# A two-layer attention kernel: keys gathered by three transfers per part, ones rows written by GpSimd, fewer loads ahead of the queries

### Which function is being tuned?

```python
x = x + _L0_xattn_ref(_layernorm(x), ctx_1024, mask, ...)    # 4 heads of 64
x = x + _L0_attn_ref(_layernorm(x), ...)                     # gated delta net
x = x + _L0_ffn_ref(_layernorm(x), ...)                      # 8 experts, best one
x = x + _L1_xattn_ref(_layernorm(x), ctx_1024, ...)          # below
x = x + _L1_attn_ref(_layernorm(x), ...)                     # linear attention with decay
x = x + _L1_ffn_ref(_layernorm(x), ...)                      # 8 experts, best two

def _L1_xattn_ref(x_1, x_2, Wq, bq, Wk, bk, Wv, bv):
    q = (x_1 @ Wq.T + bq).reshape(Bt, Tt, N_HEADS, HEAD_DIM).transpose(0, 2, 1, 3)
    k = (x_2 @ Wk.T + bk).reshape(Bt, -1, N_HEADS, HEAD_DIM).transpose(0, 2, 1, 3)
    v = (x_2 @ Wv.T + bv).reshape(Bt, -1, N_HEADS, HEAD_DIM).transpose(0, 2, 1, 3)
    scores = jnp.einsum('bhqd,bhkd->bhqk', q, k) * HEAD_DIM ** (-0.5)
    attn = jax.nn.softmax(scores, axis=-1)
    out = jnp.einsum('bhqk,bhkd->bhqd', attn, v)
    return out.transpose(0, 2, 1, 3).reshape(Bt, Tt, C)
```

### What does the change do?

The order of the six products is changed so that the key terms of a part are 0, 1, 2, then 0, 1, then 0. Each of these three runs is contiguous in `kscr`, so one half of one part takes three transfers (48, 32 and 16 rows) where it took six of 16. The ones rows are written by GpSimd in the expert block (one f32 word whose halves are two bf16 ones), no longer by a transfer. Two parts, not three, are loaded in that block; the third part's keys are issued after the queries' rows, its values after the first rows of the maximum. The weights of the last two steps are issued late in the attention, in its parts 11 and 12 (counted from 0), not before its first part.

```diff
+TWO_ONES = 1.0 + 127.0 / 65536.0
-K_TERM = (0, 1, 0, 1, 2, 0)
-Q_TERM = (0, 0, 1, 1, 0, 2)
+K_TERM = (0, 1, 2, 0, 1, 0)
+Q_TERM = (0, 0, 0, 1, 1, 2)
+K_RUNS = ((0, 3), (3, 2), (5, 1))
...
         def gather(sp, c, half):
-            for j in range(NJ):
-                sp.dma_start(krows[half][j * D1:(j + 1) * D1, c % R1].rearrange("d h m -> d (h m)"),
-                             kscr[half][c, K_TERM[j]].rearrange("(d h) b m -> d (h b m)", d=D1)
+            for j, n in K_RUNS:
+                sp.dma_start(krows[half][j * D1:(j + n) * D1, c % R1].rearrange("r h m -> r (h m)"),
+                             kscr[half][c, 0:n].rearrange("j (d h) b m -> (j d) (h b m)", d=D1)
                              ).then_inc(S(f"krows{half}_{c % R1}"), 16)
...
         def l1_loads(sp):
-            gather(sp, 0, 0)
-            gather(sp, 0, 1)
-            for half in range(2):
-                sp.dma_start(krows[half][KROWS:KONES].rearrange("p s h (r c) -> p (s h r) c", c=P),
-                             onesb[KROWS:KONES].unsqueeze(1).to_broadcast([3, R1 * H1 * HT[half], P])
-                             ).then_inc(S("krows_ones"), 16)
-            fetch_values(sp, 0)
-            for c in range(1, R1):
+            for c in range(2):
                 gather(sp, c, 0)
                 gather(sp, c, 1)
                 fetch_values(sp, c)
...
             pool.memset(run1[:], LOWEST).then_inc(S("run1_lowest"), 1)
+            pool.wait_ge(S("n31_zero"), 1)
+            pool.wait_ge(S("acc1"), 1)
+            pool.wait_ge(S("run1_lowest"), 1)
+            for half in range(2):
+                pool.memset(krows[half][KROWS:KONES].rearrange("p s h m -> p (s h m)").bitcast(F32),
+                            TWO_ONES).then_inc(S("krows_ones"), 1)
+                pool.wait_ge(S("krows_ones"), half + 1)
...
+                def late_weights(sp, part):
+                    if part == 0:
+                        o = (0, 6, 8, 10)
+                        for k, name in enumerate(("L1_attn_Wqkv", "L1_attn_Wout", "L1_attn_Wgate")):
+                            sp.dma_start(lraw[:, o[k]:o[k + 1]], wcols(a[name], o[k + 1] - o[k])).then_inc(S("lraw_in"), 16)
+                    elif part == 1:
+                        sp.dma_start(ew[:], a["L1_ffn_We"].rearrange("e (c p) d -> p (e c) d", p=P)).then_inc(S("moe1ew_in"), 16)
...
                 sp.dma_start(qrows[0:KROWS, 1], qrows[0:KROWS, 0]).then_inc(S("qrows_copy"), 16)
+                gather(sp, 2, 0)
+                gather(sp, 2, 1)
                 rows(0)
-                sp.dma_start(ew[:], a["L1_ffn_We"].rearrange("e (c p) d -> p (e c) d", p=P)).then_inc(S("moe1ew_in"), 16)
-                for k, name in enumerate(("L1_attn_Wqkv", "L1_attn_Wout", "L1_attn_Wgate")):
-                    o = (0, 6, 8, 10)
-                    sp.dma_start(lraw[:, o[k]:o[k + 1]], wcols(a[name], o[k + 1] - o[k])).then_inc(S("lraw_in"), 16)
-
+                fetch_values(sp, 2)
                 for c in range(NCH):
...
                         gather(sp, c + 3, 0)
+                    else:
+                        late_weights(sp, c + 3 - NCH)
...
-                            pe.wait_ge(S(f"krows{half}_{r}"), 16 * NJ * (c // R1 + 1))
+                            pe.wait_ge(S(f"krows{half}_{r}"), 48 * (c // R1 + 1))
...
-                        if c == 0:
-                            pe.wait_ge(S("krows_ones"), 32)
```

### What does the profiler show before the change?

How to read it: one execution, slowest core, us unless ns; L and a number is a source line. 1 busy time by engine, 2 the same in 40 slices (tenths; PEclk the granted TensorE clock), 3 DMA queues, 4 the chain that set the end, 5 groups by cost and what they waited for, 6 DMA issues and landing times. The chain is left out here.

```text
span 1299.1 us, 22645 instructions
## 1 busy us (share of the span) xinstructions
PE 1074.4 (83%) x8596; PEld 618.1 (48%) x8596; DVE 557.8 (43%) x1151; ACT 540.1 (42%) x1219; POOL 272.3 (21%) x325
## 2 busy tenths in 40 slices
PE   7999999999999999977398500887877778888966
PEld 4455455554455554544398300254444444555644
DVE  2222232232332232329963200875655655666524
ACT  2444444544444543437123200154444445545751
POOL 2434333343333343335341000000000000000000
PEclk9999999999999999989698755599889888888996
DMA  4432342322423312110000798367888778777000
GB/s 125 155 113 99 123 143 93 107 81 75 147 82 106 106 56 74 74 51 1 1 1 1 89 137 154 109 82 114 125 127 120 119 120 128 141 118 119 3 2 5
DMA packets 56740, 117.80 MB, mean 91 GB/s; under 512 B 14942, under 2 KB 43894, under 8 KB 53974
## 3 DMA queue, kind: packets, MB, share of 16 engines
q1 hardware_dynamic: 56662, 116.72, 41.2%
HBM read 81.88 MB, written 34.00 MB: 89 GB/s over the span
## 5 line engine op out<-in xcount | busy, mean ns | idle before, releaser
L1539 DVE TENSOR_REDUCE mx<-bank 128x1 f32<-128x896 f32 x224 | 239.7, 1088 | 181.4 <-PE bank L1431 180.3
L1612 ACT ACTIVATE p<-bank 128x512 f32<-128x512 f32 x392 | 213.1, 595 | 198.0 <-PE bank L1474 197.3
L481 PE MATMUL bank<-Wv,ctxT 128*128 128x512 f32 x392 | 181.5, 603 | 0.0
L1431 PE MATMUL bank<-krows,qrows 96*128 96x512 bf16 x448 | 138.2, 400 | 51.6 <-DMA qrows<-qscr 42.7
L1487 PE MATMUL bank<-p,v 128*32 128x128 f32 x3136 | 138.9, 293 | 40.1 <-issue 34.8
L1474 PE MATMUL bank<-qrows,krows 99*128 99x128 bf16 x1568 | 132.2, 231 | 22.4 <-issue 22.4
L1487 PEld LDWEIGHTS bank<-p,v 128*32 128x32 f32 x3136 | 79.7, 114 | 116.6 <-issue 73.8
L1474 PEld LDWEIGHTS bank<-qrows,krows 99*128 99x128 bf16 x1568 | 96.0, 103 | 66.2 <-issue 62.0
L554 DVE CUSTOM_DVE_ANT_0 sc<-bank,pen 128x448 f32<-128x448 f32 x112 | 65.8, 621 | 118.2 <-issue 118.2
L481 PEld LDWEIGHTS bank<-Wv,ctxT 128*128 128x128 f32 x392 | 70.1, 190 | 81.9 <-issue 81.0
L1658 POOL MEMSET blk<- 128x128 f32 x1 | 0.2, 204 | 483.5 <-POOLq L1368 483.5
(11 more groups left out here) (285 smaller groups left out, 1340.7 us busy)
## 6 DMA issues: line engine op xcount, KB each, us to landing
krows<-kscr SPq DMA_DIRECT2D x84, 256.0 KB, 9.6
krows<-kscr SPq DMA_DIRECT2D x84, 192.0 KB, 17.0
vscr<-v1s SPq DMA_DIRECT2D x14, 1004.5 KB, 4.0
v<-vscr SPq DMA_DIRECT2D x14, 1004.5 KB, 20.8
ctx<-ctx SPq DMA_DIRECT2D x14, 896.0 KB, 6.2
kscr<-kt SPq DMA_DIRECT2D x14, 768.0 KB, 3.5
kscr<-kt SPq DMA_DIRECT2D x14, 576.0 KB, 3.5
ew<-L_ffn_expert_w SPq DMA_DIRECT2D x1, 2048.0 KB, 10.7
```

Of the source, the lines that this page charges most:

```text
L481: ins = pe.matmul(bank[kv_bank(op, s)][:], ctxT0[:, i, k * P:(k + 1) * P], Wv01[:, i].rearrange("p w o -> p (w o)"), start=(i == 0), stop= ...
L1431: ins = pe.matmul(bank[b + half][:, 0:HW[half]], qrows[0:KROWS, 0, h, :], krows[half][0:KROWS, r, krow(h), :], start=True, stop=True)
L1539: dve.tensor_reduce(mx1[:, c % 2, h:h + 1], psum[:, b:b + 2, :].rearrange("p b n -> p (b n)")[:, 0:CH], AX.X, ALU.max).then_inc(S("smread1 ...
L1612: act.activation(p1[:, g % PR, :], bank[ST1[g % 3]][:], ACT.Exp).then_inc(S("exp1"), 1)
```

### How fast was the old version?

| | before |
|---|---|
| time, median of 3 (lowest to highest) | 1309.77 us (1306.67 to 1312.68) |
| the profiled execution: its time, its span | 1300.77 us, 1299.1 us |
| busy over the span: TensorE, VectorE, ScalarE, GpSimd | 83%, 43%, 42%, 21% |
| one key transfer, 16 rows of 512 or 384 columns | 256 or 192 KB |
| one part's values | 1004.5 KB |
| TensorE idle ended by "issue", probabilities times values (L1487) and scores (L1474) | 34.8 us and 22.4 us |

### What was predicted before the run?

The prediction took the SyncE queue, not an engine, to set the end where the change acts. Two overlapping savings counted once, as scores starting 36 us earlier, with steady parts unchanged: from 1310 to 1273 us, range 1257 to 1286.

### Faster or slower?

Change in run time: -7.3%.

The kernel after takes 1213.16 us (median of 4, 1208.39 to 1220.02) against 1308.78 us for the kernel before, timed beside it: a ratio of 0.927, 95% interval 0.922 to 0.932, or 95.6 us less. 1273 us was forecast, with a range of 1257 to 1286; the saving is over two and a half times the 36 us forecast. The profiled execution of the kernel after is the slowest of its four (1220.02 us, span 1218.3) and that of before is shorter than the timed ones, so the two traces differ by 80.8 us only.

What follows compares the result with a forecast made beforehand.

Steps and rivals of the forecast that it cites:

- The start of the scores: Ahead of the second attention: the query store lands near 771, scores start near 776 instead of 812.12, 36 us less.
- The memsets: End of the expert block: GpSimd's two memsets take about 20 us, from 720 to 740; queries ready near 748.
- The rate of the queue: Loads ahead of the queries: two parts, 7.6 MB at 156 GB/s, last 48 us, from 720 to about 769.
- The same bytes move per part, so I expect the steady parts to stay as they are: Attention's steady parts: unchanged bytes per part, so no change in their time was expected.
- little better for fewer, larger transfers: Attention's steady parts: perhaps a slight gain from fewer, larger transfers; no size given.
- The rival of the forecast: Attention: 48-row transfers keep the queue full, TensorE's 57 us of "issue" idle doubles, giving 1331 us; slower given 0.04.

### Why was the prediction right on the start and wrong on the parts?

The main cause of what the forecast missed: a transfer that writes 16 neighbouring partitions is slow because of where it lands. Writing 48, 32 and 16 rows per transfer made the key loads faster and shortened a wait of TensorE in nearly every part: its idle time ended by "issue" fell from 57.2 to 28.3 us. This alone is worth 59 us: with the merging undone the changed kernel took 1272.3 us, with it 1213.2.

**The start of the scores: right.** The prediction held that the queue of loads ahead of the queries, and SyncE's issuing, set when the second attention may start, and that two parts fewer bytes and no ones transfers would bring the first score matmul from 812 to 776. With the merging undone it started at 777.9, the readers of the queries were issued at 772.5 (771 forecast), and the kernel took 1272.3 us (1273 forecast).

**The memsets: sized right, but their effect on VectorE was put at nothing.** GpSimd's memsets of the ones rows took 18.1 us (20 forecast). The prediction let VectorE finish beside them, at about 737. Instead two operations of VectorE, 0.23 us each in the kernel before, took 7.37 and 7.80 us and ended within 0.04 us of the two memsets' ends; this shows in all five kernels that have the memsets, and in neither of the two that have not. VectorE's last addition in that block therefore started at 744.92, where it had started at 736.63, and the queries were ready at 753.75, not 748. In the changed kernel this cost nothing, since the store of the queries waited in the queue until 762.3. With key rows spread over the partitions the queue is free sooner: the store was issued at 754.01 and its readers already at 756.30, so there the delay lies on the path.

**The rate of the queue: mis-sized.** The 48 us for two parts took the 156 GB/s of the old transfers; with the merging undone the stretch ran at 150 GB/s. With the merged ones it ran at 184 GB/s, and the scores started at 767.7: another 10.2 us. In the traces the merging is worth these 10.2 us and 41 us in the parts (335 us against 376).

**"The same bytes move per part, so I expect the steady parts to stay as they are": the step that failed.** The parts went from 373 to 335 us: the same bytes went at a higher rate (194 GB/s per busy share, 157 before), and TensorE stood idle for 28.4 us less and was busy for 9.6 us less. Merging alone, in the kernel before, brought eleven parts from 345.3 to 308.2 us; the late weights and the third part's new place are not needed for it. The "little better for fewer, larger transfers" named the right cause, but gave it no size, and the rows to size it were there: TensorE stood 57 us idle for "issue", and the key transfers ran at a steady 123 GB/s on a queue that reached 347 to 407 GB/s when the values followed.

**From the queue to TensorE.** With nearly all key and value traffic from part 3 on left out, "issue" falls to 0.3 us, the parts take 291 us and the granted clock reads 0.99, close to the full 2.4 GHz. So in the kernel before the traffic cost 82 us in the parts: 57 us of gaps of 3.4 to 7.1 us, and slower matmuls around them (306 us busy, not 278; the granted clock averages 0.88, a mix of 2.4 and 1.2 GHz: ahead of one gap it reads 1.00 and behind it 0.50, where eight score matmuls take 1.03 us instead of 0.62). In a gap TensorE waits for no semaphore. The times of the packets say that it waits for instructions, which come through DMA as well: the trace's list of packets has an "instruction" queue that brings 16,384 bytes at a time, about three times in a part. In the kernel before, one such packet ends inside each of the 11 gaps of 3.4 to 7.1 us, and TensorE goes on 1.3 to 1.9 us after the packet's end; that packet starts 12.7 to 20.3 us after the one before it. (A twelfth gap, of 1.0 us, has no such packet.) The kernel after has 11 gaps over 1 us that "issue" ends, and all of them end 1.3 to 1.9 us behind such a packet too. With hardly any traffic the packets of parts 1 to 11 follow each other every 6 to 11 us, and no gap is over 1 us. So the traffic makes the instructions late; where a packet is held up on its way, the trace does not show. The Trainium skill (Runtime: NRT & Kernel Launch, Instruction fetch mechanics) states that instructions are fetched in blocks of 16 KiB over the sequencer's own DMA queue and that crossing a block is mostly hidden. The packet size agrees; "mostly hidden" holds here with hardly any traffic (0.3 us of "issue" idle) and with spread rows (1.7 us), not in the kernel before (57.2 us).

**Why wide transfers are faster.** Not because they are fewer: cut in two by heads, as many as before the change, they gave 1206.2 us. Not because more rows travel together: six transfers of 16 rows, with the same sources and bytes, but each into every sixth partition instead of 16 neighbours, gave 1172.9 us, against 1272.3. While only keys move, neighbours take 134 to 135 GB/s, the merged transfers 143 to 188, spread rows 219 to 223. The Trainium skill (SBUF — State Buffer, Door 1: The DMA port swizzle) states that the rate follows from how many of 16 ports the partitions reach: 4 for partitions 0 to 15, at 104 GB/s for 1 MiB, and 8 for 0 to 63. By its map the merged transfers of 48 and 32 rows reach 8 ports each, the third, of 16 rows, 4, and the spread ones 13 or 14 (the 11 or 12 expected before it ran was a miscount). The order agrees; the measured rate for 16 neighbours is higher than the page's. That the number of ports is what counts was not tested by itself.

**The rival of the forecast**, that fuller transfers would double the "issue" idle, had the right link and the wrong sign: it halved, from 57.2 to 28.3 us.

What the late weights are worth by themselves was not tried. The change without the merging gives 38 us (1310.3 to 1272.3), of which 34.2 us are the earlier start in the traces, so little is left for them.

### What carries over to other kernels?

When a transfer fills a few partitions of a tile, look at its rate (GB/s over DMA share) beside that of a transfer into all 128, and lay rows out so that one transfer spreads over the partitions; the order of a contraction's rows is free as long as both operands share it. A queue that is busy but never waited for can still hold up an engine: when idle time ended by "issue" recurs while transfers run, take the transfers away once and see what it was worth. A forecast that says "the same bytes" has still to ask whether they go at the same rate.

### What did the runs show of the hardware?

- Twelve transfers of 16 rows into every sixth partition move a part's keys at 219 to 223 GB/s; into 16 neighbours, at 134 to 135 GB/s.
- Key and value traffic cost TensorE 82 us of 373 in gaps of 3.4 to 7.1 us, in which it waits for no semaphore, and a lower granted clock; with the keys spread over the partitions, at 150 GB/s in a DMA share of 0.58, the same bytes cost 1 us (292 against 291).
- Each of the 11 gaps of 3.4 to 7.1 us in the kernel before ends 1.3 to 1.9 us after a packet of 16,384 bytes of an instruction queue.
- While a GpSimd memset over three partitions ran, two `tensor_scalar` of VectorE on 128x8 f32 took 7.37 and 7.80 us, until its end, where they take 0.23 us; a `tensor_tensor` and a `tensor_reduce` just before them took 0.17 and 0.16 us.
- A GpSimd memset over only three partitions cost as much as its length per partition says: 10.3 us for 12,288 words, 0.84 ns each.
